# Statistics of the first layer norm moved ahead of the turned tile, first loads reordered, one low part on VectorE

**Profiler page.** How to read it: one execution, slowest core, us unless ns; L and a number is a source line. 1 busy time by engine, 2 the same in 40 slices (tenths; PEclk the granted TensorE clock), 3 DMA queues, 4 the chain that set the end, 5 groups by cost and what they waited for, 6 DMA issues and landing times.

```text
span 1651.2 us, 24551 instructions
## 1 busy us (share of the span) xinstructions
PE 1590.1 (96%) x9832; PEld 1353.0 (82%) x9832; DVE 942.8 (57%) x1535; ACT 731.2 (44%) x1227; POOL 665.9 (40%) x483
## 2 busy tenths in 40 slices
PE   7999999989999999989999989998989999999998
PEld 7898666878899998768889976887668888888887
DVE  6555664366545455677768566354766455554554
ACT  3113655322587765666511156332635334353342
POOL 3875542441498873421137633212512422222321
PEclk9999999999999999999999999999999999999999
DMA  4110003123222007200001100110001111111111
GB/s 166 52 65 28 2 2 116 56 84 127 95 89 65 14 1 267 93 1 1 1 13 65 51 27 1 50 39 32 21 23 43 45 64 46 51 46 51 51 58 45
DMA packets 28580, 88.52 MB, mean 54 GB/s; under 512 B 4154, under 2 KB 4282, under 8 KB 28215
## 3 DMA queue, kind: packets, MB, share of 16 engines
q1 hardware_dynamic: 28468, 86.96, 15.4%
HBM read 85.11 MB, written 1.84 MB: 53 GB/s over the span
## 4 chain that ended last, share of the span: by engine, by line
PE 83%; DVE 8%; ACT 5%; issue 3%; POOL 1%; ACTq 0%; DVEq 0%; POOLq 0%
PE PS L261 19%; PE PS L263 18%; PE PS L262 18%; PE PS L266 7%; PE PS L1125 4%; PE PS L1462 3%; PE PS L1477 2%; PE PS L561 2%; PE PS L952 1%; PE PS L585 1%; PE PS L1709 1%; PE PS L1697 1%; PE PS L551 1%; DVE sm L1731 1%; PE PS L569 1%
## 5 line engine op out<-in xcount | busy, mean ns | idle before, releaser
L307 POOL TENSOR_TENSOR HL<-stg,HL 128x1024 fp32r<-128x1024 f32 (+2 forms) x111 | 243.8, 2199 | 543.5 <-ACT HL L302 525.5
L261 PE MATMUL PS<-XT,HL 128*128 128x448 f32 x608 | 225.0, 370 | 4.3 <-DVE XT L342 3.7
L263 PE MATMUL PS<-XT,HL 128*128 128x448 f32 x608 | 223.1, 367 | 0.0
L262 PE MATMUL PS<-XT,HL 128*128 128x448 f32 x608 | 223.1, 367 | 0.0
L302 ACT ACTIVATE HL<-stg 128x1024 fp32r<-128x1024 f32 (+2 forms) x111 | 104.5, 944 | 216.6 <-PE PS L263 200.9
L261 PE MATMUL PS<-HL,XT 128*128 128x512 f32 (+1 forms) x380 | 137.8, 363 | 2.2 <-DVE XT L1981 1.4
L263 PE MATMUL PS<-HL,XT 128*128 128x512 f32 (+1 forms) x380 | 134.8, 355 | 0.0
L262 PE MATMUL PS<-HL,XT 128*128 128x512 f32 (+1 forms) x380 | 134.8, 355 | 0.0
L261 PEld LDWEIGHTS PS<-XT,HL 128*128 128x128 f32 x608 | 115.0, 189 | 16.6 <-DVE XT L342 4.9
L262 PEld LDWEIGHTS PS<-XT,HL 128*128 128x128 f32 x608 | 115.1, 189 | 9.2
L263 PEld LDWEIGHTS PS<-XT,HL 128*128 128x128 f32 x608 | 114.9, 189 | 9.2
(11 more groups left out here) (299 smaller groups left out, 3813.7 us busy)
## 6 DMA issues: line engine op xcount, KB each, us to landing
stg<-in_wst SPq DMA_DIRECT2D x87, 512.0 KB, 3.2
stg<-in_wst SPq DMA_DIRECT2D x16, 352.0 KB, 3.0
stg<-in_wst SPq DMA_DIRECT2D x16, 320.0 KB, 3.2
wsum<-in_wfc SPq DMA_DIRECT2D x8, 512.0 KB, 3.7
wsum<-in_wpj SPq DMA_DIRECT2D x8, 512.0 KB, 3.5
raw<-in_wfc SPq DMA_DIRECT2D x8, 512.0 KB, 7.5
stg<-in_wst SPq DMA_DIRECT2D x16, 256.0 KB, 2.6
raw<-in_wpj SPq DMA_DIRECT2D x7, 512.0 KB, 7.0
```

What stands on the lines that cost most here:

```text
L261: e.matmul(out, lh, rh, start=start, stop=False)
L262: e.matmul(out, lh, rl, start=False, stop=False)
L263: return e.matmul(out, ll, rh, start=False, stop=stop)
L307: e.tensor_tensor(slot(k)[:, 1, 0:n], stg[k % NSTG][:, 0:n], slot(k)[:, 0, 0:n].bitcast(F), A.subtract).then_inc(*done("pool_w", k))
```

**Starting point.**

| | before |
|---|---|
| median of 3 runs | 1653.07 us |
| lowest, highest | 1651.83, 1654.53 us |
| span of the profiled execution | 1651.2 us |
| PE busy over the span | 1590.1 us (96%) |
| DVE, ACT, POOL busy over the span | 942.8, 731.2, 665.9 us |
| mean granted clock of TensorE | 0.992 |
| share of PE in the chain that ended last | 83% |

**Task.**

```python
def _layernorm(x, axis=-1, eps=1e-05):
    m = jnp.mean(x, axis=axis, keepdims=True)
    v = jnp.var(x, axis=axis, keepdims=True)
    return (x - m) / jnp.sqrt(v + eps)
...
        Bq, Tq, _ = x.shape
        q = (x @ Wq + bq).reshape(Bq, Tq, H, D).transpose(0, 2, 1, 3)
        k = (x @ Wk + bk).reshape(Bq, Tq, KV, D).transpose(0, 2, 1, 3)
        v = (x @ Wv + bv).reshape(Bq, Tq, KV, D).transpose(0, 2, 1, 3)
...
        k = k * cos + _rotate_half(k) * sin
```

**Modification.** The tiles no longer pass one after the other. VectorE's list is written out by hand: the statistics of tile t+1 stand ahead of the low part of tile t, and tiles 4 to 6 stand ahead of the first rotations. ScalarE's roots stand ahead of the high part of an earlier tile. On TensorE, tiles 2 to 5 are turned between the value products and tile 6 behind unit 0 (before, tiles 4 and 5 stood behind unit 0 and tile 6 behind unit 1), and six matmuls of the identity into an unused bank are added behind the turn of tile 1. The low part of the first weight piece is computed by VectorE, no longer by GpSimd. On the queue of SyncE, the rows of tiles 1 to 6 are loaded earlier, each ahead of a weight piece that preceded it, and the constants and small weights later. Nothing else of the kernel is changed.

```diff
--- before.py
+++ after.py
@@ -289,10 +289,13 @@
         def load(e, k):
             n = width(k)
             if k >= NSTG:
-                e.wait_ge(*(upon("pool_w", k - NSTG) if k - NSTG in cut_no else upon(*freed[k - NSTG])))
+                e.wait_ge(*(upon(*low_part(k - NSTG)) if k - NSTG in cut_no else upon(*freed[k - NSTG])))
                 if order[k - NSTG][0] == "kq" and order[k - NSTG][1] % 2 == 0:
                     e.wait_ge(*upon("dve_q", "K", order[k - NSTG][1] // 2))
             e.dma_start(stg[k % NSTG][:, 0:n], g["wst"][where[order[k]], :, 0:n]).then_inc(*landed(f"sp_stg{k % NSTG}", k))
+
+        def low_part(k):
+            return ("pool_w", k) if k else ("dve_w", k)
 
         def round_w(e, k):
             n = width(k)
@@ -305,19 +308,26 @@
             n = width(k)
             e.wait_ge(*upon("act_w", k))
             e.tensor_tensor(slot(k)[:, 1, 0:n], stg[k % NSTG][:, 0:n], slot(k)[:, 0, 0:n].bitcast(F),
-                            A.subtract).then_inc(*done("pool_w", k))
+                            A.subtract).then_inc(*done(*low_part(k)))
 
         def has_w(e, k):
-            e.wait_ge(*upon("pool_w", k))
+            e.wait_ge(*upon(*low_part(k)))
             return slot(k)
 
 
 
-        def ln_front(e, tag, t, dst, held=None, mv=mv, rs=rs):
+        def ln_stats(e, tag, t, mv=mv):
             k = t % 2
             e.bn_stats(st6[:, k, 0, :], x[:, t, :]).then_inc(*done("dve_ln", tag, t, "st"))
             e.wait_ge(*upon("dve_ln", tag, t, "st"))
             e.bn_aggr(mv[:, k, :], st6[:, k, 0:1, :].rearrange("p a c -> p (a c)")).then_inc(*done("dve_ln", tag, t, "mv"))
+
+        def ln_front(e, tag, t, dst, held=None, mv=mv, rs=rs):
+            ln_stats(e, tag, t, mv)
+            ln_norm(e, tag, t, dst, held, mv, rs)
+
+        def ln_norm(e, tag, t, dst, held=None, mv=mv, rs=rs):
+            k = t % 2
             e.wait_ge(*upon("act_ln", tag, t, "root"))
             e.reciprocal(rs[:, k, 2:3], rs[:, k, 1:2]).then_inc(*done("dve_ln", tag, t, "rstd"))
             if held:
@@ -360,17 +370,19 @@
             ln_turn(e, "x", 0, xn[0], 4)
             blank(8).then_inc(*done("pe_p0", "blank"))
             ln_turn(e, "x", 1, xn[1], 5)
-            for b, vh in ((0, 0), (1, 0)):
+            for i in range(6):
+                e.matmul(PS[:, 3, 0:128], C("ident"), C("ident"), start=True, stop=True)
+            for b in range(2):
                 e.wait_ge(*upon("dve_ln", "x", b, "lo"))
-                value0(e, b, vh)
-            ln_turn(e, "x", 2, xn[0], 6)
+                value0(e, b, 0)
+                ln_turn(e, "x", 2 + b, xn[b], 6 + b)
             value0(e, 0, 1)
             value0(e, 1, 1)
-            ln_turn(e, "x", 3, xn[1], 7)
-            for b in (2, 3):
+            for b in range(2, 4):
                 e.wait_ge(*upon("dve_ln", "x", b, "lo"))
-                value0(e, b, 0)
-                value0(e, b, 1)
+                for vh in range(2):
+                    value0(e, b, vh)
+                ln_turn(e, "x", 2 + b, xn[b % 2], 2 + b)
             for u, (kind, i, half) in enumerate(units0):
                 w = slot(piece[kind, i][0])
                 if u < 2 or (u > 3 and half == 0):
@@ -387,10 +399,8 @@
                     last.then_inc(*done("pe_p0", u, ab))
                 if half == 1:
                     freed[piece[kind, i][0]] = "pe_p0", u, 1
-                if u < 2:
-                    for t in range(4 + 2 * u, 6 + u):
-                        e.wait_ge(*upon("dve_ln", "x", t - 4, "lo"))
-                        ln_turn(e, "x", t, xn[t % 2], t)
+                if u == 0:
+                    ln_turn(e, "x", 6, xn[0], 6)
             for b in (4, 5):
                 e.wait_ge(*upon("dve_p0", 18, b - 4))
                 for vh in range(2):
@@ -415,20 +425,23 @@
             e.wait_ge(*upon("dve_p0", "eps", 2))
             e.activation(rs[:, 1, 1:2], eps[:, 0:1], ACT.Sqrt)
             ln_root(e, "x", 0)
+            ln_root(e, "x", 1)
             ln_hi(e, "x", 0, 4)
             round_w(e, 0)
-            ln_root(e, "x", 1)
             ln_hi(e, "x", 1, 5)
-            for t in range(2, 4):
-                round_w(e, t - 1)
-                ln_root(e, "x", t)
-                ln_hi(e, "x", t, 4 + t)
+            ln_root(e, "x", 2)
+            round_w(e, 1)
+            ln_root(e, "x", 3)
+            ln_hi(e, "x", 2, 6)
+            round_w(e, 2)
+            ln_hi(e, "x", 3, 7)
+            ln_root(e, "x", 4)
             round_w(e, 3)
-            for i in range(2):
-                for t in range(4 + 2 * i, 6 + i):
-                    ln_root(e, "x", t)
-                for t in range(4 + 2 * i, 6 + i):
-                    ln_hi(e, "x", t, t)
+            ln_root(e, "x", 5)
+            ln_hi(e, "x", 4, 4)
+            ln_root(e, "x", 6)
+            ln_hi(e, "x", 5, 5)
+            ln_hi(e, "x", 6, 6)
             for k in (4, 5, 6):
                 round_w(e, k)
             for k in range(7, 15):
@@ -454,27 +467,45 @@
             for i, v in enumerate((1e-5, 1e-6, 1e-11)):
                 e.memset(eps[:, i:i + 1], v).then_inc(*done("dve_p0", "eps", i))
             e.memset(xn[1][:, 0:128], 0.0).then_inc(*done("dve_p0", "blank"))
-            for t in range(4):
+
+            def stats(t):
                 e.wait_ge(*upon(f"sp_x{t}"))
-                ln_front(e, "x", t, xn[t % 2][:, :], (None, ("pe_p0", "blank"), ("pe_ln", "x", 0), ("pe_ln", "x", 1))[t])
-                if t < 3:
-                    ln_lo(e, "x", t, 4 + t)
+                ln_stats(e, "x", t)
+
+            def norm(t):
+                ln_norm(e, "x", t, xn[t % 2][:, :], (None, ("pe_p0", "blank"))[t] if t < 2 else ("pe_ln", "x", t - 2))
+
+            stats(0)
+            norm(0)
+            stats(1)
+            norm(1)
+            ln_lo(e, "x", 0, 4)
+            stats(2)
+            rest_w(e, 0)
+            norm(2)
+            ln_lo(e, "x", 1, 5)
+            stats(3)
+            norm(3)
+            ln_lo(e, "x", 2, 6)
+            ln_lo(e, "x", 3, 7)
+            stats(4)
+            norm(4)
             e.wait_ge(*upon("sp_bv"))
             value0_out(e, 0)
-            ln_lo(e, "x", 3, 7)
+            stats(5)
             value0_out(e, 1)
-            for u in range(2):
-                for t in range(4 + 2 * u, 6 + u):
-                    e.wait_ge(*upon(f"sp_x{t}"))
-                    ln_front(e, "x", t, xn[t % 2][:, :], ("pe_ln", "x", t - 2))
-                    if t < 6:
-                        value0_out(e, t - 2)
-                if u == 0:
-                    e.wait_ge(*upon("sp_sml"))
-                    e.wait_ge(*upon("sp_cst"))
-                rope0(e, u)
-                for t in range(4 + 2 * u, 6 + u):
-                    ln_lo(e, "x", t, t)
+            norm(5)
+            stats(6)
+            value0_out(e, 2)
+            ln_lo(e, "x", 4, 4)
+            norm(6)
+            value0_out(e, 3)
+            ln_lo(e, "x", 5, 5)
+            e.wait_ge(*upon("sp_sml"))
+            e.wait_ge(*upon("sp_cst"))
+            rope0(e, 0)
+            ln_lo(e, "x", 6, 6)
+            rope0(e, 1)
             rope0(e, 2)
             rope0(e, 3)
             e.tensor_scalar(M("sinks", S), M("sinks", S), 8.0, None, A.mult).then_inc(*done("dve_p0", "sinks8"))
@@ -501,7 +532,7 @@
                 e.wait_ge(*upon("dve_p0", u, 1))
                 e.tensor_tensor(outs[1], u2, u3, A.add).then_inc(*done("pool_p0", u, 1))
 
-            for k in range(4):
+            for k in range(1, 4):
                 rest_w(e, k)
             for u in range(3):
                 sums(u)
@@ -2411,18 +2442,18 @@
 
             rows(0)
             e.dma_start(cst[:, 0:P], g["cst"][:, 0:P]).then_inc(*landed("sp_ident"))
+            rows(1)
             load(e, 0)
-            rows(1)
+            rows(2)
             load(e, 1)
-            rows(2)
+            rows(3)
             e.dma_start(bv[:, :], g["bob"][:, 1, :]).then_inc(*landed("sp_bv"))
-            rows(3)
             load(e, 2)
+            for t in range(4, NT):
+                rows(t)
+            load(e, 3)
             e.dma_start(cst[:, P:], g["cst"][:, P:]).then_inc(*landed("sp_cst"))
             e.dma_start(sml[:, :], g["sml"]).then_inc(*landed("sp_sml"))
-            load(e, 3)
-            for t in range(4, NT):
-                rows(t)
             load(e, 4)
             e.dma_start(bo[0:S, :], g["bob"][:, 0, :]).then_inc(*landed("sp_bob", "first"))
             e.dma_start(bo[S:P, :], g["bob"][0:P - S, 0, :]).then_inc(*landed("sp_bob"))
```

**Forecast.** TensorE was taken to bound the first 55 us, with holes and half clock worth 10.9 us; 5.5 us behind and 2 us between the value products sum to 7.5 us, giving 1645.5 us, within 1641.5 to 1650.5 us.

**Effect.** Run time stayed within half a per cent, down by 0.27%.

| | before | after |
|---|---|---|
| median of 20 runs | 1653.13 us | 1649.59 us |
| lowest, highest | 1650.88, 1656.28 us | 1644.01, 1651.80 us |
| span of the profiled execution | 1651.2 us | 1649.8 us |
| device time of that execution | | 1651.62 us |
| mean granted clock in it | 0.992 | 0.992 |

The kernel became faster by 3.5 us: the ratio is 0.9973, with a 95% interval of 0.9965 to 0.9981. The gain is under half of the 7.5 us forecast. The execution that was profiled is one of the longest of its twenty, so its end says less than its first 60 us.

What follows compares the result with a forecast made beforehand.

Steps and rivals of the forecast that it cites:

- The step that failed: Between the value products: TensorE's waits shrink but do not vanish, counted as 2 us won.
- The other term of the forecast: Tiles 4 to 6 prepared under the value products: 2.2 us wait, wait before tile 6's turn and half clock go, about 5.5 us.
- The stretch beside GpSimd: Between the value products: the norm still stretches where GpSimd works on a low part beside it, 1.46 us.
- What was to stay: Before the first value product, 5.55 to about 11.5 us stays roughly as it is; unit 4's 0.62 us wait for GpSimd stays.
- The way to the other side: Under the value products: new short early holes drop the clock for 96 matmuls, costing 11 us, leaving 1656 us; slower 0.03.
- Carried to the end: After the first stage: the summed gain of 7.5 us reaches the kernel's end unchanged, giving 1645.5 us.

Runs made afterwards that it cites:

- both edits: Changed kernel with ScalarE's root of tile 5 ahead of the rounding of piece 3 and GpSimd's low parts of pieces 1 and 3 behind norms 2 and 5: 1644.91 us.

**Why the kernel became 3.5 us faster and not 7.5 us.**

The forecast was 1645.5 us, within 1641.5 to 1650.5 us; measured were 1649.59 us. The direction and the range held, the expected gain was twice the measured one.

**The main cause of the gain.** Two things became less on the path of TensorE when the tiles were interleaved. The waits behind the first value product, 5.7 us before (1.3, 1.5, 0.7 and 2.2 us), are 4.0 us after (1.2, 0.3 and 2.5 us). The time at half clock, 1.2 of 2.4 GHz, was halved: before, the granted clock was 0.53 from 41 to 48 us, where 18 matmuls took 6.39 us (7 us by 0.47, 3.3 us lost); now it is 1.00 there with 37 matmuls in 7 us, while a shorter stretch comes behind a new hole, with 0.72 from 28 to 34 us (6 us by 0.28, 1.7 us lost). 1.7 us of waiting and 1.6 us of clock are the 3.3 to 3.4 us by which the stage became shorter. This split is read from one trace of each kernel; how far more executions bear it out is said below. Unit 4, the fifth of twenty projection units, begins 3.4 us earlier (51.59 in place of 54.97 us), and the lead of 3.36 us stands at 60 us. Of the single parts, putting tile 6 back behind the first rotations cost 1.7 us at unit 4, and computing the low part of the first weight piece on GpSimd again changed less than 0.2 us once both kernels are compared at full clock. What the reordered loads and the turns between the value products are worth one by one was not measured.

**The step that failed.** The forecast held that the waits between the value products would shrink, and that 2 us were to be won there. Between the value products the waits did fall, from 2.8 to 1.6 us. But a new wait came right behind the last value product: TensorE stands 2.48 us before the turn of tile 5. It has two causes. ScalarE's list has the root of tile 5 behind the rounding of the fourth weight piece; this waits until 25.06 us for a buffer which the value products of sequence 3 still read, and the root runs at 26.02 us. So late, the norm of tile 5 falls beside GpSimd's low part of that same piece and takes 2.21 us in place of 0.55 us. With GpSimd held back and the root still behind the rounding, the hole was 0.81 us and no half clock followed; so 1.67 us of the hole are the stretch and 0.81 us the place of the root, and moving the root takes away both. The new list was followed for what VectorE had to do, not for what ScalarE's rounding had to wait for. The hole cost 2.4 us and the half clock behind it 1.6 us, together the 4.0 us that are missing at unit 4. With the root moved ahead of the rounding, one line, unit 4 began at 47.61 us, 7.4 us earlier than in the kernel before, which is the forecast of 7.5 us, and the profiled execution ended 7.4 us earlier as well; the median was 5.5 us lower (1646.70 against 1652.20 us). With the hole left in place but filled with matmuls that nobody reads, unit 4 began at 49.99 us, 1.6 us earlier than in the changed kernel. The other term of the forecast, the 5.5 us behind the value products, was sized about right: the waits of 0.7 and 2.2 us and 3.3 us of half clock went, 6.2 us, the half clock being more than the 2.75 us that the forecast took for it. Term by term, 6.2 us behind the value products and 1.2 us between them, less 2.5 us for the new wait and 1.6 us for the half clock behind it, give the 3.3 us. The loss of 4.0 us is in no term of the forecast; that the time still fell within its range, 0.9 us from the upper end, is in part luck.

**The stretch beside GpSimd.** The forecast said that a norm beside one of GpSimd's low parts is stretched, from 1.46 us before. The mechanism was right; what it would cost was not worked out for the new order. In the kernel before such norms took 1.46 to 1.50 us and once 2.27 us; in the changed kernel the norms of tiles 2 and 5 took 2.73 and 2.21 us and ended when GpSimd did (11.46 + 2.38 = 13.84 us, 26.19 + 2.34 = 28.53 us; the norms end within 0.3 us behind). With GpSimd's low parts held back until the norm was done, both took 0.55 us, while GpSimd's own instructions took 2.40 us as ever; unit 4 began at 46.37 us and the kernel took 1644.80 us against 1652.20 us. The Trainium skill, page "SBUF — State Buffer", section "Who interferes with whom", says that for the ports shared by VectorE and GpSimd whoever issues first has them for the whole instruction, while the other blocks, and that `tensor_scalar` is among the operations that can want them. The trace agrees for norm 5: GpSimd starts first, at 26.19 us, and the norm, recorded from 26.60 us, ends behind it. For norm 2 the recorded order is the other one: it starts at 11.40 us, ahead of GpSimd's 11.46 us, and was still the one held. By the page it should then have had the ports; whether it did not, or whether the records, 0.06 us apart, show the order of issue wrongly, stays open.

**The part behind the value products.** The forecast gave the waits of 0.7 and 2.2 us and 2.75 us of half clock to it. The waits went, and the half clock went from there. With the statistics, norm and turn of tile 6 alone put back behind the first rotations, a wait of 1.53 us came back, no half clock came in the profiled execution, and the kernel took 1650.13 us against 1652.20 us. So 1.7 us at unit 4 are measured for it, and the rest depends on whether the clock falls behind the hole.

**What was to stay** stayed: the first value product at 11.33 us before and 11.36 us after, unit 4's wait for GpSimd at 0.62 and 0.61 us.

**The way to the other side** was half clock under the value products, at 11 us. It did not come there: the granted clock is 1.00 from 11.36 to 28 us. A stretch of half clock came later, behind the new hole, for 1.6 us.

**Carried to the end.** The lead was to be carried unchanged. In the profiled executions it fell from 3.22 us at 325 us to 1.70 us at 360 us, came back to 3.29 us at 715 us and fell again to 1.69 us at 771 us: each step is one stretch of half clock that one of the two executions had and the other had not, at the same place of the program with the same wait in front of it (1.67 and 1.66 us, 2.63 and 2.62 us, 2.01 and 2.00 us). The twenty runs of the changed kernel say the same: in the nine with a mean granted clock of 0.995 or 0.996 the median is 1646.9 us, in the eleven with 0.991 to 0.994 it is 1650.0 us. Set side by side at one mean granted clock, the kernels differ by less than 3.5 us. At 0.993 the kernel before has a median of 1652.0 us (16 executions, from the sessions of the experiments) and the changed kernel 1650.0 us (5 executions), 2.0 us less; at 0.991, 0.992 and 0.994, with fewer executions, it is 1.4 to 2.0 us less. That is near the 1.7 us of waiting that went. The rest of the gain is clock: none of 32 executions of the kernel before has a mean above 0.994, and nine of the twenty of the changed kernel have. This split is rough: the recorded clock is rounded to 0.001, which is 1.65 us of a whole execution, and the same comparison puts the kernel with tile 6 back 0.7 to 4.1 us above the changed one, where the traces have 1.7 us at unit 4. At which places the clock falls more rarely was not counted, as one execution of each kernel is profiled.

That a lead at unit 4 reaches the end in full is not shown in the medians either. With the root moved it was 7.4 us at unit 4 and 5.5 us in the median, with GpSimd held back 8.6 and 7.4 us, with both edits 9.6 and 8.1 us. Each of these lies within the interval of its ratio, but all fall to the same side; the cause stays open.

**What to carry to other kernels.**

When a list of an in-order engine is rewritten, follow each of its waits, the weight rounding that waits for a buffer as much as the small root behind it: an instruction of 0.29 us behind a wait of 5.12 us, with the norm that it pushed beside GpSimd, cost 4.0 us. Where a short VectorE operation on the critical path meets a long GpSimd one, a wait that holds GpSimd back can pay: two GpSimd instructions of 2.4 us, each held back behind a norm of 0.55 us, gave 5.2 us at unit 4, of which some 1.6 us are a half clock behind the hole that no longer came. A gain under 0.3% is read from the start of a landmark instruction in the trace, beside the clock of both executions, and only then from medians.

**What the runs showed of the hardware.**

- The granted clock fell behind holes that are the same to 0.01 us in one kernel and not in another: 2.48 us before the turn of tile 5, followed by 0.72 between 28 and 34 us in the changed kernel and with tile 6 put back, and by 1.00 with the low part of the first weight piece on GpSimd. The same is seen later, where the program is the same in both kernels: 1.67 and 1.66 us, followed by 1.00 before and 0.83 after; 2.63 and 2.62 us, by 0.83 and 1.00; 2.01 and 2.00 us, by 1.00 and 0.83. A hole of this length thus makes half clock possible and not certain. The Trainium skill, page "TensorE: Matmul & The Clock Gate", section "What's actually happening", says that the monitor which grants the clock does not start anew with a kernel, so that the point of change differs from run to run. The differences near 340, 705 and 740 us between two traces of the same code fit this; they do not show the monitor itself.
- Each such stretch of half clock cost about the same: 1.52 us at 325 to 360 us, 1.54 us at 681 to 715 us, 1.60 us at 736 to 771 us in the table of starts.
- Matmuls can be slower at a granted clock of 1.00. With tile 6 put back, the profiled execution had 292 matmuls of the projection stage in 60 us where the changed kernel had 297, one unit following the next in 4.96 us in place of 4.87 us. It lost its lead of 1.71 us over the kernel before, all but 0.07 us, between 52 and 136 us; its time, 1654.51 us, lies 2.8 us above all others of that kernel. The windows, of that kernel and of the changed one:

```profile
60.00:120.00 60.00, 60.00 (x292) 54.51 (x291) 30.50 (x49) 6.38 (x6) 51.37 (x40) 1.00 0.17 55
```

```profile
60.00:120.00 60.00, 60.00 (x297) 55.60 (x297) 30.72 (x49) 6.37 (x6) 50.72 (x38) 1.00 0.18 61
```

The cause of this is not known.
